# Shared down projection in three f32r passes, with the low parts and the first products formed on GpSimd

### What does this kernel compute?

```python
# x, ctx: (8, 128, 256); 16 heads of 8 channels
kv  = einsum('bhil,bhjl->bijhl', k_, v_)             # k = v = ctx: symmetric products
out = causal_conv(kv, ssm_kernel) + kv * D
out = einsum('bijhl,bhil->bjhl', out, q_)            # q = layernorm(x)
x   = x + tanh(g_xattn) * out
h   = rmsnorm(layernorm(x)) * w_norm                 # 1024 tokens, width 256
sel, w = top_k(softmax(h @ w_router), 4)             # 32 experts, hidden size 176
y   = scatter of w * (silu(h_e @ w_gate[e]) * (h_e @ w_up[e])) @ w_down[e]
sh  = (silu(h @ sw_gate) * (h @ sw_up)) @ sw_down    # shared expert, hidden size 704
sh  = sigmoid(h @ w_shared_gate) * sh
x   = x + tanh(g_ffn) * (layernorm(x) + y + sh)
```

### Which lines change?

The first four heads' products are formed by GpSimd instead of VectorE, and another set of sums goes to GpSimd (seven as before). The low parts of the shared gate and up weights are formed chunk by chunk. The shared down weights and the activations of the five full chunks are split into a high part (copied to f32r by ScalarE) and a low part (subtracted by GpSimd), and their down matmuls run in three f32r passes; the chunk of 64 rows stays in f32. The gains and the base pass of the first half are done later. TensorE's order of stages is not changed.

```diff
-        on_pool = (2, 4, 6, 8, 10, 12, 14)
+        on_pool = (4, 6, 7, 9, 10, 12, 14)
...
+        splits = lambda v: v - v // CH
+        whole_chunk = lambda v: v % CH < CH - 1
...
-            sp.wait_ge(split_lo, 4)
+            sp.wait_ge(split_lo, 2 * CH - 1)
             w_load(sp, 0)
             w_load(sp, 1)
...
+            def low_part(v):
                 pool.wait_ge(split_hi, 1)
+                m = rows_of(v)
+                starts = (v * P, FS + FS % P + v * P) if m == P else (v * P,)
+                for f0 in starts:
+                    f = slice(f0, f0 + (P if m == P else 2 * m))
+                    nc.gpsimd.tensor_tensor(sgu[1][:, :, f], sgu_raw[:, :, f], sgu[0][:, :, f].bitcast(F32),
+                                            ALU.subtract).then_inc(split_lo, 1)
+            def down_low(i):
+                pool.wait_ge(sdn_hi_ready, 1)
...
+                nc.gpsimd.tensor_tensor(sds[1][:, i], sdn[:, i], sds[0][:, i].bitcast(F32), ALU.subtract).then_inc(sdn_lo_ready, 1)
+            def act_low(v):
+                pool.wait_ge(sa_hi_ready, splits(v) + 1)
...
+                nc.gpsimd.tensor_tensor(sas[1][:, v % 2], sa[:, v % 2], sas[0][:, v % 2].bitcast(F32),
+                                        ALU.subtract).then_inc(sa_lo_ready, 1)
...
+            pairs(0, 0, (0, 1, 2))
             add_skip(0)
+            pairs(0, 1, (0,))
             add_skip(1)
-            pool.wait_ge(kv0_ready, 3)
-            for hc in range(1, HC):
+            pairs(0, 1, (1, 2))
+            add_skip(2)
+            for hc in range(2, HC):
                 pairs(0, hc, (0, 1, 2))
                 add_skip(hc + 1)
             pool.wait_ge(skip_added, HC + 1)
-            sum_units(2)
+            pairs(1, 0, (0, 1, 2))
             sum_units(4)
-            pairs(1, 0, (0, 1, 2))
             sum_units(6)
             pairs(1, 1, (0, 1, 2))
-            sum_units(8)
+            sum_units(7)
+            sum_units(9)
             pairs(1, 2, (0, 1, 2))
             sum_units(10)
             pairs(1, 3, (0, 1, 2))
+            sum_units(12)
             low_part(0)
-            low_part(1)
-            sum_units(12)
-            low_part(2)
-            low_part(3)
             sum_units(14)
             count_choices(0)
+            low_part(1)
+            down_low(0)
+            low_part(2)
+            down_low(1)
+            act_low(0)
+            low_part(3)
+            low_part(4)
+            low_part(5)
+            act_low(1)
             scale_rows(0)
             token_numbers(0)
+            down_low(2)
+            down_low(3)
+            down_low(4)
+            act_low(2)
             scale_rows(1)
             token_numbers(1)
+            act_low(3)
+            act_low(4)
 
             pool.wait_ge(rows_ready, 1)
...
+            for v in range(CH, 2 * CH - 1):
+                act_low(v)
...
+            def sa_high(v):
+                act.wait_ge(sa_ready, v + 1)
...
+                A(sas[0][:, v % 2], sa[:, v % 2], ACT.Copy).then_inc(sa_hi_ready, 1)
...
             logits_out(0)
-            base(0)
+            act.wait_ge(in_sdn, 32)
+            act.wait_ge(kv_ready, 3 * Q * HC)
+            A(sds[0][:], sdn[:, 0:CH - 1], ACT.Copy).then_inc(sdn_hi_ready, 1)
             sh_silu(0)
             choice_numbers(0)
             ranks_out()
             sh_silu(1)
+            sa_high(0)
             A(primed[:, 1:2], primed[:, 0:1], ACT.Sqrt)
             roots(1)
             rows(1)
             rows_T_out(1, 0)
             rows_T_out(1, 1)
+            sa_high(1)
             sh_silu(2)
             logits_out(1)
             sh_silu(3)
+            sa_high(2)
             choice_numbers(1)
...
+            base(0)
             base(1)
             sh_silu(4)
+            sa_high(3)
             sh_silu(5)
+            sa_high(4)
...
             for v in range(CH, 2 * CH):
                 sh_silu(v)
+                if v > CH:
+                    sa_high(v - 1)
...
-                if v >= 2:
+                if v >= 2 and whole_chunk(v - 2):
+                    dve.wait_ge(sa_lo_ready, splits(v - 2) + 1)
+                elif v >= 2:
                     dve.wait_ge(sdn_done, v - 1)
...
-            dve.wait_ge(in_ctx[0], 16)
-            product(V, 0, 0, 0, kv0_ready)
-            product(V, 0, 0, 1, kv0_ready)
-            product(V, 0, 0, 2, kv0_ready)
...
-                    if k == 3:
-                        gains(0)
...
             sh_mul(0)
+            gains(0)
             add_out(2)
...
+                if v < CH:
+                    pe.wait_ge(split_lo, min(2 * v + 2, 2 * CH - 1))
                 if v == 0:
                     pe.wait_ge(t_out, 1 + NB)
-                    pe.wait_ge(split_lo, 4)
...
+                if whole_chunk(v):
+                    pe.wait_ge(sa_lo_ready, splits(v) + 1)
+                    pe.wait_ge(sdn_lo_ready, i + 1)
+                    parts = [(sas[a][:, v % 2], sds[w][:, i]) for w, a in PARTS]
+                else:
+                    parts = [(sa[0:m, v % 2], sdn[0:m, i])]
                 for j in range(QB):
-                    last = T.matmul(B_ACC[j // 2][:, (j % 2) * D:(j % 2 + 1) * D], sa[0:m, v % 2, j * P:(j + 1) * P], sdn[0:m, i],
-                                    start=(i == 0 and j % 2 == 0), stop=(i == CH - 1 and j % 2 == 1))
+                    for n, (a, w) in enumerate(parts):
+                        last = T.matmul(B_ACC[j // 2][:, (j % 2) * D:(j % 2 + 1) * D], a[:, j * P:(j + 1) * P], w,
+                                        start=(i == 0 and j % 2 == 0 and n == 0),
+                                        stop=(i == CH - 1 and j % 2 == 1 and n == len(parts) - 1))
```

More of the change, by code:

```diff
@@ L37, in build @@
     RX, RY = 8, 4
+    WARM = 40
+    OWN_Q = 3
     CH = -(-FS // P)
@@ L72, in build @@
         rv = sb("rv", [P, 2, QB])
-        z_bias, b_scale, b_bias, b_gain = (sb(n, [P, QB]) for n in ("z_bias", "b_scale", "b_bias", "b_gain"))
+        z_bias = sb("z_bias", [P, QB])
+        b_scale, b_bias, b_gain = (sb(n, [P, 2, QB]) for n in ("b_scale", "b_bias", "b_gain"))
         z = sb("z", [P, B, D])
@@ L105, in build @@
         xs = [sb(n, [P, 2, QT], F32R) for n in ("xs_hi", "xs_lo")]
+        sds = [sb(n, [P, CH - 1, D], F32R) for n in ("sdn_hi", "sdn_lo")]
         sa = sb("sa", [P, 2, QT])
+        sas = [sb(n, [P, 2, QT], F32R) for n in ("sa_hi", "sa_lo")]
         act_g = sb("act_g", [P, 2, F])
@@ L155, in build @@
             "dve_step mv_ready sd_ready rq_ready q_ready q_ready_dve t_in t_out t_out_dve diag_ready skip_added")
-        kv_ready, kv0_ready, unit_done, unit_read, oT_ready, oT_shared, halved, oT_out, x1_ready = sems(
-            "kv_ready kv0_ready unit_done unit_read oT_ready oT_shared halved oT_out x1_ready")
+        kv_ready, unit_done, unit_read, oT_ready, oT_shared, halved, oT_out, x1_ready = sems(
+            "kv_ready unit_done unit_read oT_ready oT_shared halved oT_out x1_ready")
         mv2_ready, rv_got, norm_ready, gain_ready, z_ready, base_ready, xnT_out, xnT_ready, logits_done, arg_ready, ex_ready, half_ready = sems(
@@ L165, in build @@
             "xs_hi_ready xs_ready gate_done up_done ssilu_done sa_ready sdn_done sy_read")
+        sdn_hi_ready, sdn_lo_ready, sa_hi_ready, sa_lo_ready = sems("sdn_hi_ready sdn_lo_ready sa_hi_ready sa_lo_ready")
         added, acc_done, log_copied, rank_copied, onehot_ready, paired = sems(
@@ L292, in pairs @@
                 for n in parts:
-                    pool.wait_ge(in_ctx[2 if g else 1], 16)
+                    pool.wait_ge(in_ctx[2 if g else min(hc, 1)], 16)
                     if g * HC + hc >= KR:
@@ L296, in pairs @@
                     product(nc.gpsimd, g, hc, n, kv_ready)
-            def low_part(i):
+            def low_part(v):
                 pool.wait_ge(split_hi, 1)
[L300 to L303, removed]
+                m = rows_of(v)
[6 more added lines that the diff above has]
+                pool.wait_ge(sdn_hi_ready, 1)
+                if i == 0:
+                    pool.wait_ge(unit_read, PAIRS)
+                nc.gpsimd.tensor_tensor(sds[1][:, i], sdn[:, i], sds[0][:, i].bitcast(F32), ALU.subtract).then_inc(sdn_lo_ready, 1)
+            def act_low(v):
+                pool.wait_ge(sa_hi_ready, splits(v) + 1)
+                if v == 0:
+                    pool.wait_ge(oT_out, 4)
+                if v >= 2:
+                    pool.wait_ge(sdn_done, v - 1)
+                nc.gpsimd.tensor_tensor(sas[1][:, v % 2], sa[:, v % 2], sas[0][:, v % 2].bitcast(F32),
+                                        ALU.subtract).then_inc(sa_lo_ready, 1)
             def sum_units(w):
@@ L413, in normalise @@
                 act.wait_ge(rq_ready, g + 1)
-                for b in range(QB * g, QB * g + (GB if g == 0 else QB)):
+                for b in range(QB * g, QB * g + (OWN_Q if g == 0 else QB)):
```

(32 more changed lines are left out.)

### What does the profiler show before the change?

How to read it: one execution, slowest core, us unless ns; L and a number is a source line. 1 busy time by engine, 2 the same in 40 slices (tenths; PEclk the granted TensorE clock), 3 DMA queues, 4 the chain that set the end, 5 groups by cost and what they waited for, 6 DMA issues and landing times.

```text
span 206.0 us, 2939 instructions
## 1 busy us (share of the span) xinstructions
PE 180.0 (87%) x888; PEld 139.1 (68%) x888; DVE 117.3 (57%) x298; ACT 81.5 (40%) x193; POOL 126.9 (62%) x140
## 2 busy tenths in 40 slices
PE   0299499978869999989999999899999998999990
PEld 0266376645657887777777777677777776888870
DVE  0858979999997959443253332223333222138895
ACT  2470664009525756013463444244344432811110
POOL 3289999999998252277787777777777435200000
PEclk9999999999999999999999999999999999999998
DMA  5899999800049986033599999989733211299602
GB/s 137 306 405 379 275 303 386 303 14 2 0 148 292 308 293 220 1 93 111 139 296 319 299 308 317 319 262 315 260 104 107 89 39 50 64 339 348 216 0 102
DMA packets 21262, 42.58 MB, mean 207 GB/s; under 512 B 3078, under 2 KB 14283, under 8 KB 21248
## 3 DMA queue, kind: packets, MB, share of 16 engines
q1 hardware_dynamic: 17600, 34.05, 50.1%
q0 software_dynamic: 3072, 8.08, 12.7%
q10 hardware_dynamic: 576, 0.27, 0.6%
HBM read 32.22 MB, written 10.49 MB: 207 GB/s over the span
## 4 chain that ended last, share of the span: by engine, by line
PE 57%; POOL 19%; DVE 13%; DMA 5%; issue 4%; ACT 0%; DVEq 0%; POOLq 0%; ACTq 0%
PE banks L1089 14%; PE banks L1010 12%; PE banks L1110 11%; PE banks L1023 8%; POOL kv L262 6%; POOL sgu_lo L302 4%; DMA y_scratch<-toep,row_to 3%; POOL prod L310 3%; PE banks L1077 3%; DVE x_sb L873 3%; PE banks L1101 3%; PE banks L924 2%; DMA x_sb<-in_x 2%; POOL toep L346 2%; POOL y_scratch L351 2%
## 5 line engine op out<-in xcount | busy, mean ns | idle before, releaser
L351 POOL DMA_INDIRECT y_scratch<-toep,row_to x32 | 33.4, 1044 | 16.5 <-ACT toep L499 9.4
L346 POOL DMA_INDIRECT toep<-z_scratch,row_of x32 | 31.4, 982 | 17.1 <-DVE row_of L715 7.6
L775 DVE TENSOR_TENSOR act_u<-act_g,banks 128x176 f32<-128x176 f32 x32 | 10.8, 338 | 41.7 <-ACT act_g L493 41.7
L924 PE MATMUL banks<-kv,toep 128*128 128x384 f32 x64 | 27.3, 510 | 5.5 <-DVE prod L621 3.9
L1089 PE MATMUL banks<-wgu,xeT 128*128 128x352 f32 x80 | 27.0, 460 | 0.0
L1023 PE MATMUL banks<-sdn,sa 128*128 128x256 f32 (+1 forms) x96 | 23.0, 382 | 0.7 <-DVE sa L760 0.7
L1110 PE MATMUL banks<-wdn,toep 88*128 88x256 f32 x80 | 20.8, 382 | 1.7 <-DVE toep L781 1.0
L499 ACT ACTIVATE toep<-banks 128x256 f32<-128x256 f32 x32 | 12.3, 384 | 24.0 <-PE banks L1110 14.7
L262 POOL TENSOR_TENSOR kv<-ctxT 128x512 f32<-128x512 f32 x21 | 21.3, 1041 | 0.6 <-DVE kv L262 0.6
L781 DVE COPY toep<-banks 88x256 f32<-88x256 f32 x32 | 13.5, 421 | 13.6 <-PE banks L1101 13.6
L1023 PEld LDWEIGHTS banks<-sdn,sa 128*128 128x128 f32 (+1 forms) x96 | 17.8, 189 | 4.1 <-DVE sa L760 1.2
(11 more groups left out here) (130 smaller groups left out, 330.8 us busy)
## 6 DMA issues: line engine op xcount, KB each, us to landing
wgu<-in_w_gate_up SPq DMA_DIRECT2D x10, 704.0 KB
kv<-in_w_gate_up SPq DMA_DIRECT2D x6, 704.0 KB
y_scratch<-xnT SPq DMA_DIRECT2D x1, 4096.0 KB, 25.5
kv<-y_scratch SPq DMA_DIRECT2D x8, 512.0 KB, 7.2
wdn<-in_L_ffn_w_down SPq DMA_DIRECT2D x10, 352.0 KB
kv<-in_L_ffn_w_down SPq DMA_DIRECT2D x6, 352.0 KB
toep<-in_L_xattn_ssm_kernel SPq DMA_DIRECT2D x3, 512.0 KB, 8.9
wgu<-in_sw_gate_up SPq DMA_DIRECT2D x2, 704.0 KB, 10.1
```

Source lines behind the costliest of these rows:

```text
L346: nc.gpsimd.indirect_dma_start(xe[:, e % RX], None, z_dram, bass.IndirectOffsetOnAxis(ap=row_of[:, e:e + 1], axis=0)).then_inc(in_xe[e % R ...
L351: nc.gpsimd.indirect_dma_start(y_dram, bass.IndirectOffsetOnAxis(ap=row_to[:, e:e + 1], axis=0), ye[:, e % RY], None, bounds_check=TOPK * ...
L775: V.tensor_tensor(act_u[:, e % 2], act_g[:, e % 2], bank[e % 2][:, F:2 * F], ALU.mult).then_inc(a_ready, 1)
L924: T.matmul(o, toep[:, h, 0:P], pairs, start=True, stop=False)
```

### How long did it take before?

| | |
|---|---|
| time, median of 3 runs | 210.29 us (208.17 to 211.03) |
| the profiled execution's own time | 207.91 us |
| its span | 206.0 us |
| TensorE (PE) busy | 180.0 us, 87% |
| GpSimd (POOL) busy | 126.9 us, 62% |
| VectorE (DVE) busy | 117.3 us, 57% |
| ScalarE (ACT) busy | 81.5 us, 40% |
| chain that ended last, by engine | PE 57%, POOL 19%, DVE 13%, DMA 5%, issue 4% |

### What was predicted before the run?

VectorE and GpSimd together were taken to bound the front, TensorE the stretch to the gathers and the tail. Terms of 15 us added and 5 taken gave about 10 us slower: 220 us, range 212.5 to 227.

### Faster or slower?

The kernel now needs 10.8% more time.

The changed kernel takes 232.38 us (median of 4 runs, 231.50 to 233.22) against 209.80 us before on the same chip, now also the median of 4: a ratio of 1.108, with a 95% interval of 1.099 to 1.117, or 22.6 us slower. The profiled executions stand a little further apart, 231.3 us of span for 206.0. The change also puts 40 transposes at the head of TensorE's queue, which the diff above leaves out; they run from 2.30 to 9.52 us, ahead of TensorE's first data. No run leaves them out. It also has ScalarE normalise three of the first four rows of q instead of two.

A forecast was written before the change was run, and what follows sets the result against it.

The forecast's parts named there:

- the front: Up to the first shared gate/up chunk: earlier chunk 0, mostly given back by chunk 1's late low part, leaving 0 to 3 us.
- The tail: Last stage: each down chunk waits for the next chunk's silu, a copy and a subtraction; about 6 us lost.
- The down passes in f32r take 1.4 us instead of 1.73: Each down chunk: twelve f32r passes estimated at 1.4 us, against 1.73 us as eight passes.
- That takes 3 us off the path: Down chunks: 0.35 us less each, eight times on the path, 3 us gained.
- Down chunk 1 waits about 3 us: Down chunk 1: waits for ScalarE to empty the row transposes, then copy and subtraction; 1 + 0.6 + 1.3, 3 us.
- Down chunk 3 waits 2 to 4 us: Down chunk 3: waits behind both base passes and a silu, 2 to 4 us.
- The low part ahead of the gathers: First half's last low part, ahead of the gathers, needs the chunk after the slot rows; 3 us added.
- 15 us added and 5 taken: Whole kernel: new waits add 15 us, savings take 5, about 10 us slower.

### Why was the prediction wrong?

The direction was right, the size was not: about 10 us slower (220 us) were forecast, 22.6 us were measured (232.38 us), outside a range that ended at 227 us. Two steps failed: the front, forecast as a gain of 0 to 3 us, lost 2.7, and the fall of TensorE's clock behind its long waits, put at nothing, cost 3.0. The tail, put at 6 us, was sized too low.

**The main cause** is the chain of a ScalarE copy and a GpSimd subtraction between each activation and its down chunk, placed in the engines' queues where TensorE must wait for it. With as many f32r passes but without the chain (the low parts left out of the sum) the kernel took 216.06 us, so the chain makes 16.3 us of the 22.6. TensorE waited 17.5 us ahead of down chunks, for 0.7 before. With the down part undone altogether 4.7 us were left (214.97 us for 210.22 before on that chip). In that kernel's trace down chunk 1 begins 2.9 us later than before, behind the new order at the front, and the gathers lose 2.6 us more to the store of the rows, behind the late weight loads. No run separates these two, or the products moved to GpSimd and the 40 new transposes. The 1.6 us that are still missing are 1.1 us by which f32r without the chain was slower than f32, and 0.4 us between the two measurements of the kernel before.

Point by point:

- *The down passes in f32r take 1.4 us instead of 1.73.* Right: 1.43 us at the full clock, 0.119 us a pass. *That takes 3 us off the path* held in the changed kernel, as far as one run shows: with the copies and subtractions made and waited for but f32 down chunks it took 237.24 us for 232.38, 4.9 us more, and 2.5 of them in the tail (40.8 us for 38.3). Without the chain, f32r took 216.06 us and f32 214.97, since the gathers then waited for the store of the rows.
- *Down chunk 1 waits about 3 us, behind the row transposes and ScalarE's emptying of them.* Right: 3.5 us.
- *Down chunk 3 waits 2 to 4 us behind the base passes.* About right: 2.0 us, of which GpSimd's scaling of rows and token numbers, ahead of the subtraction in its queue, made the last 1.0 us (copy done at 94.3 us, subtraction begun at 95.25). Down chunk 2, which the forecast left out, waited 1.2 us more.
- *The low part ahead of the gathers holds them for 3 us.* Right in the trace, where they started 2.8 us sooner with that chunk put back to f32. The kernel then took 230.28 us, 2.1 less, of which 0.7 can be the difference between two measurements of the kernel before.
- *The tail loses about 6 us, because each copy stands behind the next chunk's silu.* The mechanism was right and the size low. The five waits were 1.7, three times 1.2, and 2.7 us, about 8 in all, and the chunk behind the last of them ran at the lower clock (1.2 us more). From the first gate/up chunk of the second half to the end it takes 38.3 us for 31.0, 7.3 more with the shorter passes counted. With the copy moved ahead of the silu the kernel took 227.54 us, 4.8 less.
- *At the front 0 to 3 us are won.* Here the step failed: 2.7 us were lost by the end of chunk 1's first passes (the next gate/up passes begin at 66.81 us for 64.12). Chunk 0 did start 1.8 us sooner. But the low part of chunk 1 was ready at 62.7 us (VectorE's onehot done at 60.0 where about 59 was forecast, 1.3 us of counting, 1.4 us of subtraction), and in the kernel before, that chunk had started at 61.45 us without a wait. Starting chunk 0 early won nothing, since chunk 1 came 1.3 us late; the other 1.4 us of the 2.7 are the clock (its six passes took 2.73 us for 1.36).
- *The clock was not in the sum.* After a wait of 2.89 us TensorE ran chunk 1's passes at intervals of 0.43 us for 0.23, and after the wait of 3.5 us ahead of down chunk 1 the logits took 3.3 us for 1.7; the granted clock was 0.69 of full from 80 to 90 us. That is the step between 2.4 and 1.2 GHz. With the five waits in the middle filled by matmuls that add zeros the granted clock stayed at 1.00 from 60 to 100 us and the kernel took 229.36 us, 3.0 us less. The Trainium skill, page "TensorE: Matmul & The Clock Gate", section "Part 1: The HAM clock gate", says that a clock gate holds the array at 1.2 GHz when it has been idle and at 2.4 GHz when busy; the trace agrees, with these two intervals.
- *The late weight loads were not in the sum.* They begin at 72.7 us for 58.5, because they wait for the last low part. In the changed kernel this hides behind the later gathers. With the down part undone it shows: the slot rows were there at 89.1 us, the store of the rows landed at 91.2 us, and the gathers started at 92.03.

The sum was 15 us added and 5 taken. Of the 5 taken, the front turned from a gain of 0 to 3 us into a loss of 2.7; the shorter passes did their part. The clock, put at nothing, added 3 (part of it at the front), the wait ahead of down chunk 2, also put at nothing, 1.2. The tail's waits alone were about 2 over its term of 6. These pieces overlap and are not a new sum. The experts' stage, between the first expert's gate/up and the tail, took 83.9 us for 82.3; what makes these 1.6 us stays open.

### What carries over to other kernels?

A pass that saves 0.3 us a chunk did not pay here, since its operands came through two more engines: count, for each new operand, what stands ahead of it in each engine's queue, and what the next thing behind it on that queue is (here the gathers). One line moved on an engine that is 38% busy gave back 4.8 us. When TensorE gets new waits like the two of 2.9 and 3.5 us here, add the price of the work after them at half the clock, and when a load is gated later, look at what queues behind it.

### What did the runs show of the hardware?

- Added TensorE work made a kernel faster: 52 matmuls of zeros in waits took 3.0 us off (229.36 us for 232.38), with the granted clock at 1.00 instead of 0.69 to 0.83 from 60 to 90 us.
- The same wait did not cost the same each time. Behind the wait of 2.89 us ahead of gate/up chunk 1 the changed kernel started all six passes 0.43 to 0.59 us apart. The kernel with the down part undone had the same wait of 2.89 us, and its first five passes still started 0.23 to 0.33 us apart; only from 63.65 us on was it slow.
- With f32 passes the chain of copies and subtractions cost 6 us more than with f32r passes (22.3 for 16.3 us, the first from one run). One reason is in the traces: after its wait down chunk 1 runs at the lower clock, where its eight f32 passes are busy for 3.75 us, as the line below from the kernel with the chain and f32 chunks shows, and the twelve f32r passes of the changed kernel take 2.7 us. The rest was not taken apart.

```profile
77.71 3.75 PE L1088 MATMUL banks<-sdn,sa 128*128 128x256 f32 x8 [3.47 <-issue]
```

- GpSimd's scaling of the second four rows took 4.79 us at 89.5 us in the changed kernel, and 3.87 us in the kernel before, where the first four took 2.81. Beside both of the longer ones VectorE was comparing slot numbers, for 3.0 us and for 1.9 us of the time. The Trainium skill, page "GPSIMD Engine Reference", section "1. Specifications", says that GpSimd shares its SBUF interfaces with VectorE and contends with VectorE instructions that read two SBUF inputs; the times fit that, but no run isolates it.
